# Attentional factorization machine on 8 cores: how many row gathers are in flight at once

## The chip, the cores and the metric

The kernel runs on all 8 cores of one Trainium2 chip (two dies, cores 0 to 3 and 4 to 7). The cores share nothing: each takes an eighth of the batch, with its own copy of the tables. Time is that of the slowest core, in microseconds of the device.

## The reference

4096 examples have 40 fields each; each field is an index into a table of 100,000 rows. `V_table` has rows of K = 64 floats, `lin_table` one float. For each example:

```
embd = V_table[x]                                   # 40 x 64
pw[i,j] = embd[i] * embd[j]                         # all 40 x 40 pairs, 64 long
scores[i,j] = relu(pw[i,j] @ W1 + b1) @ W2 + b2
probs = softmax(scores, over j)
weighted = sum over i, j of probs[i,j] * pw[i,j]
y = sigmoid(sum of lin_table[x] + weighted @ Wf + bf)
```

All is float32.

## The kernel before

A core has 512 examples: two groups g of two halves h of 128. An example is a partition when its rows are gathered. The host lays the table out twice as rows of 65 floats, `lin_first` (linear value, then the 64) and `lin_last`, and one gather brings one field of one half: 128 rows of 260 bytes, one to each partition. A group needs 40 x 2 = 80 gathers, r = 0 to 79; gather r brings field r // 2 of half r % 2 into `raw`. The two groups make 160, all issued by POOL (line 257), in order. Gather r of group 1 is counted as 80 + r where all 160 are counted through.

Four fields make a block, so a group has ten blocks m, and block m is complete with gathers 8m to 8m+7. TensorE **turns** a block (line 275): four transposes of 128x128 bring the fields into the layout with K and half on the partitions, and ScalarE copies the result to `et` (line 372).

The pairs are worked off in 52 **steps** per group, s = 0 to 51 for group 0 and 52 to 103 for group 1. Most steps cross one block with another (16 pairs at once); "near" and "far" steps hold the pairs within a block or in two neighbouring ones. In a step VectorE forms the products (line 445; in a near step lines 450 to 452, in a far step 455), TensorE multiplies them with W1 (line 323, 16 matmuls), ScalarE applies bias and relu (line 407), and TensorE multiplies that with W2 (line 338, 8 matmuls, one step later). The products of step s may run up to four steps ahead of TensorE. Block m of group 0 is first used at `FIRST[m]`: steps 0, 2, 4, 8, 12, 18, 24, 33, 41 for m = 1 to 9. Its turn stands in TensorE's order behind the W1 matmuls of an earlier step: blocks 0 and 1 ahead of all, then blocks 2 to 9 at steps 1, 3, 7, 10, 15, 20, 29, 37. The ten blocks of group 1 are turned at steps 47, 48, 50, 52, 56, 60, 64, 68, 72, 76. This order is written out by hand in `TURNS`; each engine runs its instructions in order.

After each 16 steps the scores collected are staged by ScalarE and turned by TensorE (line 285), and VectorE places them in `table` (lines 511 to 526). From step 78 on, TensorE also forms Gram matrices of `et` (line 309), and at the end come softmax, the weighted sum, and the output.

What POOL waits for ahead of a gather, in order: group 1's index list (loaded by SP); for r = 4 to 55 of group 0 (`SINGLY`), that gather r-1 has landed; for some r (`ASKED_AT`), that TensorE has worked off a given step: in group 0 r = 32, 36, ..., 76 ask for all ahead of steps 1, 3, 4, 6, 8, 10, 12, 14, 17, 19, 22, 24; in group 1 r = 4e asks for all ahead of step 26 + 2e. Landing is counted by one semaphore per block, `rows_there[g][m]`, which every gather of the block raises by 16. Three others wait for a block's full count: TensorE ahead of its turn, VectorE in `linear_part`, and SP, which loads group 1's indices and the later constants when block 2 of group 0 is there.

Of the kernel before, what the change touches and what calls it, by code (L numbers as in the profile page):

```python
# [27 lines left out]
HALVES = 2  # L28
FPC = BANK // P
# [5 lines left out]
HRING = 4  # L35
ZRING = 2
GRAM_ROWS = 12
SINGLY = (4, 56)


def steps_of(blocks):
# [21 lines left out]

def attentional_fm(nc, x_idx, lin_first, lin_last, W1, b1, W2, b2, Wf, bf, sorting, out):
    G, _, FH = x_idx.shape
    F = FH // HALVES
    K = W1.shape[0]
    ROW = K + 1
    BLOCKS = F // FPC
# [8 lines left out]
    with ExitStack() as ctx:  # L78
# [3 lines left out]
        def sem(name):  # L82
            return ctx.enter_context(nc.semaphore(name))
# [40 lines left out]
        slot_zero = sem("slot_zero")  # L124
        slot_ready = sem("slot_ready")
        idx_loaded = [sem(f"idx_loaded{g}") for g in range(G)]
        rows_there = [[sem(f"rows{g}_{m}") for m in range(BLOCKS)] for g in range(G)]
        turned = sem("turned")
        emptied_act = sem("emptied_act")
        emptied_dve = sem("emptied_dve")  # L130
# [31 lines left out]
        def units_before(step):  # L162

            return len([1 for g, k, _ in UNITS if g * NS + k < step])
# [33 lines left out]
        def turn_bank(n):  # L198
            return TURN_BANKS[n % 2]
# [19 lines left out]
        @block.sync  # L219
        def _(sp):  # L220
            def twice(t, columns):

                return bass.AP(tensor=t.tensor, offset=0, ap=[[0, HALVES], [columns, K], [1, columns]])

            sp.dma_start(idx[:, 0, :], x_idx[0]).then_inc(idx_loaded[0], 16)
            sp.dma_start(w1[:], twice(W1, K)).then_inc(w_loaded, 16)
            sp.dma_start(b1_col[:], twice(b1, 1)).then_inc(w_loaded, 16)
            sp.dma_start(w2_col[:], twice(W2, 1)).then_inc(w_loaded, 16)

            sp.wait_ge(rows_there[0][2], 16 * FPC * HALVES)  # L230
            for g in range(1, G):
                sp.dma_start(idx[:, g, :], x_idx[g]).then_inc(idx_loaded[g], 16)
            sp.dma_start(sorter[:], sorting).then_inc(more_loaded, 16)
            sp.dma_start(b2_col[:], b2.rearrange("(a o) -> a o", o=1).to_broadcast([P, 1])).then_inc(more_loaded, 16)
            sp.dma_start(wf_col[:], twice(Wf, 1)).then_inc(more_loaded, 16)
            sp.dma_start(bf_col[:], bf.rearrange("(a o) -> a o", o=1).to_broadcast([P, 1])).then_inc(more_loaded, 16)

            sp.wait_ge(y_ready, 1)
            sp.dma_start(out.rearrange("(c p) -> c p", p=P), y_rows[:]).then_inc(stored, 16)
            sp.wait_ge(stored, 16)  # L240

        @block.gpsimd
        def _(pool):
            nc.gpsimd.memset(ident[:], 0.0).then_inc(id_zero, 1)
            pool.wait_ge(id_zero, 1)
            nc.gpsimd.affine_select(out=ident[:], in_=ident[:], compare_op=ALU.not_equal, fill=1.0, base=0,
                                    pattern=[[-1, P]], channel_multiplier=1).then_inc(id_ready, 1)
            for g in range(G):
                pool.wait_ge(idx_loaded[g], 16)
                for r in range(FH):  # L250
                    if g == 0 and SINGLY[0] <= r < SINGLY[1]:

                        pool.wait_ge(rows_there[g][(r - 1) // (FPC * HALVES)], 16 * ((r - 1) % (FPC * HALVES) + 1))
                    if (g, r) in ASKED_AT:

                        pool.wait_ge(z_done, units_before(ASKED_AT[g, r]))
                    nc.gpsimd.indirect_dma_start(  # L257
                        out=raw[:, g, r // HALVES, ROW * (r % HALVES):ROW * (r % HALVES + 1)], out_offset=None,
                        in_=(lin_first, lin_last)[r % HALVES],
                        in_offset=bass.IndirectOffsetOnAxis(ap=idx[:, g, r:r + 1], axis=0)).then_inc(  # L260
                            rows_there[g][r // (FPC * HALVES)], 16)

        @block.tensor
        def _(pe):
            def bank_free(n):

                if n >= 2:
                    pe.wait_ge(emptied_act if by_act(ORDER[n - 2]) else emptied_dve, emptied_count(n - 2))

            def turn_fields(n):  # L270
                _, g, m = ORDER[n]
                bank_free(n)
                pe.wait_ge(rows_there[g][m], 16 * FPC * HALVES)
                for j in range(FPC):
                    mm = nc.tensor.transpose(ps[:, turn_bank(n), P * j:P * (j + 1)], raw[:, g, FPC * m + j, 1:1 + HALVES * K],  # L275
                                             ident[:])
                mm.then_inc(turned, 1)

            def turn_scores(n):
                _, g, b = ORDER[n]  # L280
                bank_free(n)
                pe.wait_ge(more_loaded, 16 * N_MORE)
                pe.wait_ge(scores_staged, g * NB + b + 1)
                for j in range(FPC):
                    mm = nc.tensor.matmul(ps[:, turn_bank(n), j:BANK:FPC], stage[:, P * j:P * (j + 1)], sorter[:], start=True,  # L285
                                          stop=True)
                mm.then_inc(turned, 1)
# [56 lines left out]
            for n in turns_at(-1, ("et",)):  # L344
                turn_fields(n)
            pe.wait_ge(w_loaded, 16 * N_WEIGHTS)
            pe.wait_ge(slot_ready, HALVES)
            for s in range(G * NS):
                hidden(*divmod(s, NS))
                for n in turns_at(s, ("block",)):  # L350
                    turn_scores(n)
                for n in turns_at(s, ("et",)):
                    turn_fields(n)
                parts = turns_at(s, ("gram",))
                if parts:
                    gram_part(*parts)
                for n in turns_at(s, ("dot",)):
                    turn_dots(n)
                if s > 0:
                    scores(*divmod(s - 1, NS))  # L360
# [68 lines left out]
        def _(dve):  # L429
# [28 lines left out]

            def linear_part(g):
                for m in range(BLOCKS):  # L460
                    dve.wait_ge(rows_there[g][m], 16 * FPC * HALVES)
                nc.vector.tensor_reduce(linear[:, HALVES * g:HALVES * (g + 1)],
                                        raw[:, g, :, 0:HALVES * ROW:HALVES * ROW - 1].rearrange("p f h -> p h f"), AX_X,
                                        ALU.add).then_inc(lin_done, 1)
# [111 lines left out]
            for s in range(LAST + 1):  # L576
                product(s)
                if s == FIRST[BLOCKS - 1] + 2:
                    linear_part(0)
                if s == NEXT_AT[BLOCKS - 1] + 2:  # L580
                    linear_part(1)
                for n in turns_at(s - AHEAD, ("block",)):
                    keep_scores(n)
                for n in turns_at(s - AHEAD, ("gram",)):
                    if not by_act(ORDER[n]):
                        keep_gram(n)
                for n in turns_at(s - AHEAD, ("dot",)):
                    keep_dots(n)
                n = s - GRAM_AT - 1
                if 0 <= n < len(GRAM_PARTS):  # L590
                    scale_part(n)
                if s == NS + 8:
                    soft_start(0, 0)
                if s == NS + 10:
                    soft_start(0, 1)
                if s == NS + 17:
                    soft_total(0, 0)
                if s == NS + 19:
                    soft_total(0, 1)
# [25 lines left out]
def build_program(shapes):  # L625
    nc = bass.Bass("TRN2", target_bir_lowering=False)
    args = [nc.dram_tensor(n, shape, dt, kind="ExternalInput").ap() for n, (shape, dt) in shapes.items()]
    groups = shapes["x_idx"][0][0]
    args.append(nc.dram_tensor("y", (groups * HALVES * P,), F32, kind="ExternalOutput").ap())
    attentional_fm(nc, *args)  # L630
    return nc
# [20 lines left out]
```

## Time and profile before

| | |
|---|---|
| median of 3 runs | 558.53 us (558.14 to 558.67) |
| the profiled execution | 558.29 us |
| its span, core 1, the slowest | 556.7 us |
| spans of cores 0 to 7 | 550.2, 556.7, 556.5, 554.5, 548.3, 548.7, 549.5, 550.2 us |
| busy on core 1 | PE 72%, VectorE (DVE) 57%, ScalarE (ACT) 45%, GpSimd (POOL) 39% |
| DMA | 6411 packets, 6.13 MB, 5.34 MB of them by the gathers |

The page divides the span into 40 slices of 13.9 us; each digit is the busy share in tenths. The chain is the path of waits followed back from the last instruction. "Granted clock" (PEclk) is TensorE's clock as a share of full speed. Rows are of core 1 unless another core is named.

### The profile page before, as it was taken

The numbers are of one execution on the slowest core, as the hardware profiler recorded it, in microseconds if no ns is written. First come the engines' busy times: TensorE is split into PE (matmuls) and PEld (weight loads), VectorE is DVE, ScalarE is ACT, GpSimd is POOL, SyncE is SP. The second block draws the span as 40 slices with busy tenths as digits, with TensorE's granted clock in tenths as the row PEclk, the third lists the DMA queues.
The fourth block names the chain that finished last, engine by engine and source line by source line (L and its number), as shares of the span: only waits on it lengthen the run. The fifth ranks groups of instructions, "written<-read, shape, count | busy, mean of one in ns | idle before, by whom it ended". The sixth has DMA issues, their size and how long they took to land.

```text
span 556.7 us, 9667 instructions; the slowest of 8 cores (548.3 to 556.7 us)
## 1 busy us (share of the span) xinstructions
PE 401.2 (72%) x3721; PEld 130.5 (23%) x3721; DVE 315.5 (57%) x309; ACT 252.2 (45%) x257; POOL 218.5 (39%) x166
## 2 busy tenths in 40 slices
PE   0003251556274799999999899999999979999800
PEld 0001010111021222222222232223236635344200
DVE  0003030515063576667665365999988876777696
ACT  0101221242334366575664464787765535555612
POOL 4323333323233888888888357884000000000000
PEclk9999757595778788888888788999999989999965
DMA  1000010000000000100111001000000000000000
GB/s 17 10 12 10 10 18 10 11 12 8 13 11 10 18 18 19 21 18 19 22 19 24 14 16 20 14 17 11 1 2 4 4 2 4 1 1 1 1 1 0
DMA packets 6411, 6.13 MB, mean 11 GB/s; under 512 B 3676, under 2 KB 3808, under 8 KB 6368
## 3 DMA queue, kind: packets, MB, share of 16 engines
q0 software_dynamic: 5120, 5.34, 5.2%
q8 instruction: 32, 0.52, 0.4%
q1 hardware_dynamic: 1248, 0.19, 0.2%
q14 instruction: 11, 0.09, 0.1%
HBM read 5.51 MB, written 0.00 MB: 10 GB/s over the span
## 4 chain that ended last, share of the span: by engine, by line
PE 57%; DMA 25%; issue 9%; DVE 6%; another core or an unknown queue 1%; ACT 1%; POOL 1%; POOLq 0%; DVEq 0%; ACTq 0%
PE ps L323 32%; PE ps L338 16%; DMA raw<-lin_last,idx 13%; DMA raw<-lin_first,idx 12%; PE ps L309 4%; PE ps L295 2%; PE ps L275 1%; PE ps L285 1%; DVE dot L553 1%; ACT hid L407 1%; DVE summed L555 1%; DVE mx L538 1%; DVE total L546 1%; POOL raw L257 1%
## 5 line engine op out<-in xcount | busy, mean ns | idle before, releaser
L445 DVE TENSOR_TENSOR prod<-et 128x2048 f32<-128x2048 f32 x90 | 203.7, 2288 | 188.8 <-ACT et L372 148.4
L407 ACT ACTIVATE hid<-ps,b_col 128x1024 f32<-128x1024 f32 x206 | 221.8, 1117 | 146.7 <-PE ps L323 137.1
L323 PE MATMUL ps<-prod,w 64*64 64x512 f32 x1648 | 227.3, 671 | 10.8 <-DVE prod L445 7.4
L257 POOL DMA_INDIRECT raw<-lin_first,idx x80 | 118.3, 1479 | 89.7 <-DMA raw<-lin_last,idx 59.5
L257 POOL DMA_INDIRECT raw<-lin_last,idx x80 | 99.4, 1243 | 73.4 <-DMA raw<-lin_first,idx 55.6
L338 PE MATMUL ps<-hid,w_slot 128*32 128x512 f32 x824 | 127.2, 674 | 0.7 <-ACT hid L407 0.4
L323 PEld LDWEIGHTS ps<-prod,w 64*64 64x64 f32 x1648 | 57.9, 144 | 177.9 <-issue 176.8
L275 PE MATMUL ps<-ident,raw 128*128 128x128 f32 x80 | 16.9, 348 | 113.3 <-DMA raw<-lin_last,idx 113.3
L372 ACT COPY et<-ps 128x512 f32<-128x512 f32 x20 | 11.7, 583 | 93.5 <-PE ps L275 89.2
L275 PEld LDWEIGHTS ps<-ident,raw 128*128 128x128 f32 x80 | 10.9, 172 | 130.2 <-issue 130.2
L338 PEld LDWEIGHTS ps<-hid,w_slot 128*32 128x32 f32 x824 | 17.3, 112 | 65.8 <-issue 63.5
L309 PEld LDWEIGHTS ps<-scaled,et 64*40 64x40 f32 x1024 | 25.6, 192 | 8.3 <-issue 8.3
L309 PE MATMUL ps<-scaled,et 64*40 64x40 f32 x1024 | 25.1, 258 | 2.9 <-DVE table L520 2.9
L365 PE MATMUL ps<-ident,prob 128*4 128x128 f32 x1 | 0.4, 371 | 24.8 <-ACT prob L426 24.8
L473 DVE TENSOR_SCALAR scaled<-et,wf_col 128x960 f32<-128x960 f32 (+1 forms) x11 | 14.2, 1287 | 2.4 <-ACT et L372 2.4
L481 DVE COPY raw<-ps 104x480 f32<-104x480 f32 (+1 forms) x11 | 7.1, 642 | 13.1 <-PE ps L309 13.1
L393 ACT ACTIVATE table<-table 128x800 f32<-128x800 f32 (+2 forms) x8 | 6.7, 866 | 17.1 <-DVE table L541 17.1
L450 DVE TENSOR_TENSOR prod<-et 128x1024 f32<-128x1024 f32 x10 | 12.2, 1220 | 3.5 <-PE ps L323 3.5
L488 DVE COPY dot<-ps 128x320 f32<-128x320 f32 x20 | 9.4, 492 | 8.3 <-PE ps L295 8.3
L372 ACT ACT_TABLE_LOAD x1 | 1.3, 1283 | 23.8 <-PE ps L275 23.8
L295 PEld LDWEIGHTS ps<-ident,raw 104*128 104x128 f32 x80 | 9.7, 205 | 8.1 <-issue 8.1
L380 ACT COPY raw<-ps 104x480 f32<-104x480 f32 (+1 forms) x11 | 6.0, 546 | 12.1 <-PE ps L309 12.0
(36 smaller groups left out, 122.7 us busy)
## 6 DMA issues: line engine op xcount, KB each, us to landing
raw<-lin_first,idx POOLq DMA_INDIRECT x80, 2.4
raw<-lin_last,idx POOLq DMA_INDIRECT x80, 2.4
idx<-x_idx SPq DMA_DIRECT2D x2, 40.0 KB, 1.8
sorter<-sorting SPq DMA_DIRECT2D x1, 64.0 KB
w<-W SPq DMA_DIRECT2D x1, 32.0 KB
b_col<-b SPq DMA_DIRECT2D x2, 0.5 KB
w_col<-W SPq DMA_DIRECT2D x1, 0.5 KB
wf_col<-Wf SPq DMA_DIRECT2D x1, 0.5 KB
```

The source lines that it names most:

```text
L257: nc.gpsimd.indirect_dma_start(out=raw[:, g, r // HALVES, ROW * (r % HALVES):ROW * (r % HALVES + 1)], out_offset=None, in_=(lin_first, lin ...
L275: mm = nc.tensor.transpose(ps[:, turn_bank(n), P * j:P * (j + 1)], raw[:, g, FPC * m + j, 1:1 + HALVES * K], ident[:])
L295: mm = nc.tensor.transpose(ps[:, turn_bank(n), P * j:P * j + GP], gram[h][0:GP, FPC * q + j:P * F:F], ident[0:GP, 0:GP])
L309: mm = nc.tensor.matmul(ps[GSTEP * g:GSTEP * g + F, turn_bank((first, second)[h]), F * r:F * (r + 1)], et[half, g, b + r:F * P:P], scaled[ ...
L323: mm = nc.tensor.matmul(ps[K * xy:K * (xy + 1), 2 * (u % ZRING) + h, :], w1[half, :], prod[half, (g * NS + k) % RING, q, :], start=True, s ...
L338: mm = nc.tensor.matmul(ps[32 * c:32 * c + 32, SCORE_BANKS[number % 2], :], w2_slot[:, 32 * t:32 * t + 32], hid[:, u % HRING, BANK * h:BAN ...
L372: nc.scalar.copy(et[:, g, BANK * m:BANK * (m + 1)], ps[:, turn_bank(n), :]).then_inc(emptied_act, 1)
L407: nc.scalar.activation(hid[:, u % HRING, :], z, ACT.Relu, bias=b1_col[:, 0:1]).then_inc(hid_ready, 1)
L445: ins = nc.vector.tensor_tensor(to.rearrange("p q (i x) -> p q i x", i=FPC), one.unsqueeze(1).to_broadcast([P, CHUNKS, FPC, P]), other.uns ...
L450: nc.vector.tensor_tensor(to[:, 0:2], both, both, ALU.mult)
L473: nc.vector.tensor_scalar(scaled[:, n % 2, :, 0:rows, :], et[:].rearrange("p g (f b) -> p g b f", b=P)[:, :, b:b + rows, :], wf_col[:, 0:1 ...
L488: nc.vector.tensor_copy(dot[:, :, h, FPC * q:FPC * (q + 1), :], src).then_inc(emptied_dve, 1)
```

## The change

POOL waits ahead of a gather until the gather two before it has landed, for all 160, but for the first eighteen of group 0 (2 + `FREE`), which wait for no landing; before, gathers 4 to 55 of group 0 waited for the one right before, and all others for none. The waits of `ASKED_AT` stay. Since two gathers may now be in flight at once, each block's landings are counted by two semaphores, one per half, so that a count names one gather; whoever waits for a block waits for both.

```diff
-SINGLY = (4, 56)
+IN_FLIGHT = 2
+FREE = 16
@@
-        rows_there = [[sem(f"rows{g}_{m}") for m in range(BLOCKS)] for g in range(G)]
+        rows_there = [[[sem(f"rows{g}_{m}_{h}") for h in range(HALVES)] for m in range(BLOCKS)] for g in range(G)]
@@ SP
-            sp.wait_ge(rows_there[0][2], 16 * FPC * HALVES)
+            for h in range(HALVES):
+                sp.wait_ge(rows_there[0][2][h], 16 * FPC)
@@ POOL
-                    if g == 0 and SINGLY[0] <= r < SINGLY[1]:
-                        pool.wait_ge(rows_there[g][(r - 1) // (FPC * HALVES)], 16 * ((r - 1) % (FPC * HALVES) + 1))
+                    if r >= IN_FLIGHT + FREE * (g == 0):
+                        e = r - IN_FLIGHT
+                        pool.wait_ge(rows_there[g][e // (FPC * HALVES)][e % HALVES], 16 * (e // HALVES % FPC + 1))
                     if (g, r) in ASKED_AT:
                         pool.wait_ge(z_done, units_before(ASKED_AT[g, r]))
                     nc.gpsimd.indirect_dma_start(
@@
-                            rows_there[g][r // (FPC * HALVES)], 16)
+                            rows_there[g][r // (FPC * HALVES)][r % HALVES], 16)
@@ TensorE, turn_fields (VectorE's linear_part alike)
-                pe.wait_ge(rows_there[g][m], 16 * FPC * HALVES)
+                for h in range(HALVES):
+                    pe.wait_ge(rows_there[g][m][h], 16 * FPC)
```

The first two gathers of group 1 wait for no landing either, since the count starts anew there (`r >= 2`).

## Rows read from the trace of the kernel before

**Rows 1.** The page: busy time, tenths of two engines, and GB/s, in 40 slices.
```profile
PE 401.2 (72%) x3721; PEld 130.5 (23%) x3721; DVE 315.5 (57%) x309; ACT 252.2 (45%) x257; POOL 218.5 (39%) x166
PE   0003251556274799999999899999999979999800
POOL 4323333323233888888888357884000000000000
GB/s 17 10 12 10 10 18 10 11 12 8 13 11 10 18 18 19 21 18 19 22 19 24 14 16 20 14 17 11 1 2 4 4 2 4 1 1 1 1 1 0
```

**Rows 2.** The page: the chain that ended last, by engine.
```profile
PE 57%; DMA 25%; issue 9%; DVE 6%; another core or an unknown queue 1%; ACT 1%; POOL 1%; POOLq 0%; DVEq 0%; ACTq 0%
```

**Rows 3.** The chain in order of time: start us, us, what.
```profile
10.70 2.33 DMA raw<-lin_first,idx
13.79 2.41 DMA raw<-lin_last,idx
...
181.54 2.46 DMA raw<-lin_last,idx
...
205.91 2.27 PE ps L323 x16
...
209.37 2.27 PE ps L323 x16
...
365.15 1.88 PE ps L323 x16
368.02 1.88 PE ps L323 x16
```

**Rows 4.** POOL's timeline, second and fourth gather: start, us, ..., [idle before].
```profile
5.11 0.94 POOL L257 DMA_INDIRECT raw<-lin_last,idx  x1 [0.27 <-issue]
...
7.54 0.94 POOL L257 DMA_INDIRECT raw<-lin_last,idx  x1 [0.27 <-issue]
```

**Rows 5.** TensorE's timeline, 0 to 190 us: turns (L275) and products (L323).
```profile
22.64 1.09 PE L275 MATMUL ps<-ident,raw 128*128 128x128 f32 x4 [22.64 <-DMA raw<-lin_last,idx]
...
102.21 1.09 PE L275 MATMUL ps<-ident,raw 128*128 128x128 f32 x4 [17.12 <-DMA raw<-lin_last,idx]
...
116.75 1.95 PE L323 MATMUL ps<-prod,w 64*64 64x512 f32 x16
129.09 1.09 PE L275 MATMUL ps<-ident,raw 128*128 128x128 f32 x4 [10.39 <-DMA raw<-lin_last,idx]
...
155.96 1.09 PE L275 MATMUL ps<-ident,raw 128*128 128x128 f32 x4 [13.06 <-DMA raw<-lin_last,idx]
...
184.13 1.09 PE L275 MATMUL ps<-ident,raw 128*128 128x128 f32 x4 [10.83 <-DMA raw<-lin_last,idx]
```

**Rows 6.** Groups of POOL, 184 to 350 us: count, busy us, mean ns, idle before.
```profile
L257 POOL DMA_INDIRECT raw<-lin_first,idx x44 | 74.8, 1701 | 25.8 <-PE ps L323 15.2 <-issue 10.5
L257 POOL DMA_INDIRECT raw<-lin_last,idx x44 | 55.3, 1256 | 11.9 <-issue 11.6 <-PE ps L323 0.3
```

**Rows 7.** POOL's timeline at 363 us, where VectorE has no gap.
```profile
363.43 1.93 POOL L257 DMA_INDIRECT raw<-lin_last,idx  x1 [0.27 <-PE ps L323]
365.62 1.93 POOL L257 DMA_INDIRECT raw<-lin_first,idx  x1 [0.27 <-issue]
```

**Rows 8.** TensorE's timeline: the last turn of group 1.
```profile
407.17 0.66 PE L275 MATMUL ps<-ident,raw 128*128 128x128 f32 x4
```

**Rows 9.** Windows, core 1 then core 3: busy by engine, PEclk, DMA share, GB/s.
```profile
193.00:353.00 160.00, 156.34 (x1045) 38.75 (x1048) 100.13 (x106) 94.44 (x93) 123.18 (x86) 0.81 0.10 19
354.00:411.00 57.00, 57.00 (x476) 15.57 (x472) 53.82 (x49) 45.24 (x48) 25.12 (x14) 1.00 0.05 10
...
188.00:290.00 102.00, 98.42 (x812) 25.72 (x804) 77.33 (x74) 71.12 (x71) 88.78 (x50) 1.00 0.09 18
```

**Rows 10.** The chain between 300 and 316 us, ScalarE's two waits.
```profile
303.87 2.46 another core or an unknown queue
...
306.99 4.51 another core or an unknown queue
```

More of the change, by code:

```diff
@@ L460, in linear_part @@
                 for m in range(BLOCKS):
-                    dve.wait_ge(rows_there[g][m], 16 * FPC * HALVES)
+                    for h in range(HALVES):
+                        dve.wait_ge(rows_there[g][m][h], 16 * FPC)
                 nc.vector.tensor_reduce(linear[:, HALVES * g:HALVES * (g + 1)],
```

## The prediction

> **What bounds the kernel now.** I read the page first, then the chain of waits, then the timeline of POOL, TensorE and VectorE in the first 190 us, and last the windows with the granted clock. On the page PE is busy for 72% of the span, but its row of tenths starts almost empty, while POOL moves along at three tenths [rows 1]. The chain puts 25% on DMA [rows 2]. In order of time, these DMAs are a ladder of single gathers, one after the other, from 7.54 us to 184.00 us, and after it the chain is TensorE alone [rows 3]. So the kernel has two parts with two bounds: up to 184 us the gathers, behind that PE.
>
> The ladder's step is 3.16 us (10.70 to 13.79 to 16.97): 2.39 us from issue to landing and 0.77 us until POOL issues the next. The four gathers ahead of it, which wait for nothing, start every 1.21 us, 0.94 busy and 0.27 between, and the fourth still lands 2.39 us after its issue [rows 3, 4]. TensorE takes a block of four fields when its eight gathers have landed: the turns of blocks 0 to 6 are seven, the first at 22.64 us, those of blocks 3 to 6 at 102.21, 129.09, 155.96 and 184.13 [rows 5], each some 0.14 us after the last landing (181.54 + 2.46 = 184.00). I call the last of these T6. From T6 to the end are 556.65 - 184.13 = 372.5 us.
>
> **The change, part by part.** *Eighteen gathers in place of four go without a wait.* At 1.213 us each, r7 starts at 5.11 + 6 x 1.213 = 12.39 and r15 at 22.09. Nothing in the trace shows eighteen behind each other in the waited part, but from r56 on gathers wait for none and POOL sends 44 + 44 in 153.9 us (130.1 busy, 0.27 between each), 1.75 us each, while the bytes moved stand at 18 to 24 GB/s against 10 to 13 in the ladder [rows 1, 6]: the queue takes them as fast as they come. So block 0 lands at 14.8 (before 22.5), block 1 at 24.5 (before 48.1). Had the queue needed 3.16 us for each, block 1 would land at 5.11 + 15 x 3.16 = 52; had it nothing to add, 24.5. I take 24.5, the start of the stream being the nearest row.
>
> *Two in flight.* A gather now waits for the one before the last, so a pair takes 3.16 us, 1.58 each, if nothing is in POOL's way. VectorE is: where it runs without a gap, a gather's 0.94 us become 1.93 and they start every 2.20 us (363.43, 365.62) [rows 7]. The wait itself then costs nothing: a gather issued in 1.93 us lands 1.45 later, and 3.38 + 0.77 is 4.15, under two times 2.20. Block by block, 1.58 where VectorE is idle and 2.20 beside its products:
> - Block 2 (r16 to r23): r16 at 23.3 and r17 at 24.5 free, then three pairs, 34.0 + 2.4 = 36.4, and 1 us for the products of steps 0 and 1: 37.4 (before 73.85).
> - Block 3: four pairs are 12.64; the products that follow block 2's turn hit three of the eight, + 2.5: 52.5 (before 102.1).
> - Blocks 4, 5 and 6: each turn is followed by 9 to 14 us of products, so half or more of eight gathers at 2.20, the rest at 1.58: some 15 each, 67.5, 82.5 and 98.
>
> *What is late next.* TensorE. From turn 3 it needs 16.5 us until it is ready for turn 4 (102.21 to 116.75 + 1.95), from turn 4 13.8, from turn 5 17.3, all with a cold start in them [rows 5]. So T3 = 52.6, T4 = the later of 67.6 and 69.1, T5 = the later of 82.6 and 82.9, T6 = the later of 98.1 and 100.2. From block 4 on the rows and TensorE are about even, so gathers faster still would bring nothing more, and slower ones cost their delay once.
>
> [...]
>
> *The asks (waits for z_done) stay.* Only the landing waits of r56 to r159 are new. They cost nothing at 1.58 to 2.20, as above. The asks hold POOL if TensorE lags: r52 asks for step 9's products to be through, at some 80, and POOL comes to it at 86; r60 for step 13's, at 94, and it comes at 103. No hold, margins of 6 to 9 us.
>
> *Group 1's rows.* Their first ask is met at about 222 in the trace (step 21's products start at 205.91, step 26 is four steps of 3.46 and its own 2.27 later) [rows 3], 138 after the change. Eighty gathers at 2.20 land by 138 + 176 + 3 = 317. The last is wanted by the turn at 407.17, moved to 407.17 - 83.9 = 323 [rows 8]. At the 1.75 of the ungated stretch they are there by 281. So even the slow end holds, by 6 us.
>
> *More semaphores, one more wait each on SP, PE and VectorE.* They are passed when the rows are there; SP loads group 1's indices at 38 in place of 74, wanted at 138, and the sorter, wanted at step 17. Nothing.
>
> **The sum.** Own time of the profiled execution 558.29 = span 556.65 + 1.64. The part up to T6 shrinks by 184.13 - 100.2 = 83.9: span 472.7. Two things inside the rest may move. First, the granted clock: 0.81 from about 193 to 353, then 1.00 [rows 9], a step 3.46 us (205.91 to 209.37) and then 2.87 (365.15 to 368.02) [rows 3]. That stretch costs 160 x (1 - 2.87 / 3.46) = 27.3 us. It begins some 9 us into the dense work; moved to between 62 and 95, up to 38 us of it lie ahead of T6, where TensorE has waits to lose: between 0 and 38 x 0.17 = 6.5 back, I take 2. Second, core 1 pauses for 2.46 + 4.51 = 7.0 us at steps 47 and 48, ScalarE released by what the profile doesn't name [rows 10]; core 0 ends at 550.2 with hardly any of it. Whether it comes again can't be read; bounds 0 and 7.0 back, I take 3.5. Span 472.7 - 2 - 3.5 = 467.2, time 468.8, which I round to 469. The profiled time is 0.24 below the median of 558.53, which is nothing here.
>
> **Rivals.**
> 1. *The clock stays at 0.81.* For it: the load grows denser and starts earlier. Against: the trace lets go at 353 with PE at 100% and VectorE too. Price: about 160 us of dense work now run at 1.00 behind 353 [rows 9] and would take 0.2 more, + 32: 469 + 32 = 501. The Trainium skill ("TensorE: Matmul & The Clock Gate", The HAM clock gate) has this rule: with three cores of a die in dense matmuls, the die goes to 13/16 and holds there while the load lasts. The fall to 0.81 agrees, the release doesn't. 10%.
> 2. *No such stretch, or a short one*, as on core 3, at 1.00 from 188 to 290 [rows 9]: up to 27 back, 442 to 455. But cores of one die differed, and the slowest core counts. 6%.
> 3. *Group 1's rows are late.* Two in flight loses its slot beside dense products: at 2.6 us each the last lands at 138 + 208 + 3 = 349, 26 after it is wanted: 495. It begins at (323 - 138) / 80 = 2.3. For it: the gathers' mean of 1.70 us on one table [rows 6] hides single ones far above 1.93. Against: the 2.20 of the densest stretch. 8%.
> 4. *Slower: the landings don't overlap.* If two in flight land one behind the other, or a wait for the one before the last returns no sooner, all 142 waited gathers take 3.16, also the 104 from r56 on that now run free at 1.75. The last lands at 24.5 + 142 x 3.16 + 2.4 = 476, and the 149.5 us from the turn at 407.17 to the end follow: 627. It decides from (407 - 27) / 142 = 2.7 us for each. Against it: the fourth free gather's 2.39 and the 1.75. 4%.
> 5. *The change hardly does what it says*, because the asks hold POOL to TensorE's pace: blocks 4 to 7 would then each come some 5 us late, 490. Margins of 6 to 9 speak against it. 4%.
>
> **How the numbers follow.** The forecast has 68%, its own range 459 to 481 (both optional terms gone or full, 5 us on T6). Rival 1 and 3 reach to 501, rival 2 down to 442; I take 454 to 500, which leaves out about two in ten. Faster by over 0.2% (1.1 us, what a measurement of this kernel can tell from none): all but rival 4 and a remainder, 95%; within it 1%; slower 4%.
>
> **What would show it.** POOL's first 18 gathers 1.21 us apart; turns of blocks 1, 3 and 6 near 24.7, 53 and 100; pairs of gathers at 3.2 to 4.4 us; DMA's share in the chain down from 25% to about 10; 0.81 for some 160 us; no wait of the turns for DMA behind T6, the group 1 turns included; the last turn near 322. Wrong if T6 is above 110, if a turn of group 1 waits for rows, if gathers land later than 4 us after issue, or if the clock is 0.81 at the end.

## The result, and the profile after

The kernel with the change takes 485.76 us (three runs: 484.82, 485.76, 492.31) against 558.53 before: a ratio of 0.869 [0.8665, 0.8715]. Forecast were 469 us and a range of 454 to 500. The profiled execution took 484.82 us; its slowest core is core 2 with a span of 483.2 us, the others lie between 472.0 and 482.3. (Some executions, such as the one of 492.31, run at a lower granted clock on one or both dies; comparisons leave them out.)

The page of core 2 after, in the lines that answer to [rows 1] and [rows 2]: busy time, tenths of PE, POOL and the granted clock, GB/s, all in 40 slices (here of 12.1 us), and the chain by engine.

```profile
PE 374.7 (78%) x3721; PEld 127.0 (26%) x3721; DVE 315.1 (65%) x309; ACT 251.2 (52%) x257; POOL 242.9 (50%) x166
...
PE   0055397979999999993887957978999799999600
...
POOL 5776577678787878867677866773000000000000
PEclk9998788988999999997799879988999899999955
...
GB/s 23 25 19 25 19 17 18 19 17 15 18 12 18 15 17 14 14 19 15 19 18 18 12 21 14 18 19 8 3 4 3 3 3 1 1 1 1 1 0 0
...
PE 43%; issue 20%; DMA 14%; POOL 14%; DVE 7%; ACT 1%; POOLq 0%; DVEq 0%; ACTq 0%
```

PE is dense from the tenth slice on (109 us), where it was from the fifteenth (195 us). POOL runs at five to eight tenths without a break up to 330 us, and the chain gives POOL and the DMAs the same share, with 20% "issue", time in which an engine waits for nothing that the profile names. So the gathers still bound a good part of the kernel; before, POOL had 1% of the chain.

The timeline of TensorE on core 2: turns of blocks 3 and 6 of group 0, and of blocks 0, 2, 3, 6 and 9 of group 1 (start, us, ..., idle before and what ended it). They answer to [rows 5, 8].

```profile
55.95 1.08 PE L279 MATMUL ps<-ident,raw 128*128 128x128 f32 x4 [6.59 <-DMA raw<-lin_last,idx]
...
105.41 1.08 PE L279 MATMUL ps<-ident,raw 128*128 128x128 f32 x4 [3.27 <-DMA raw<-lin_last,idx]
...
205.18 0.66 PE L279 MATMUL ps<-ident,raw 128*128 128x128 f32 x4
...
216.50 0.63 PE L279 MATMUL ps<-ident,raw 128*128 128x128 f32 x4 [0.37 <-DMA raw<-lin_last,idx]
231.59 1.09 PE L279 MATMUL ps<-ident,raw 128*128 128x128 f32 x4 [9.58 <-DMA raw<-lin_last,idx]
...
283.56 1.09 PE L279 MATMUL ps<-ident,raw 128*128 128x128 f32 x4 [6.05 <-DMA raw<-lin_last,idx]
...
332.76 0.63 PE L279 MATMUL ps<-ident,raw 128*128 128x128 f32 x4 [2.32 <-DMA raw<-lin_last,idx]
```

T6 came from 184.13 to 105.41. From there all is fast up to 205.18; then every turn from block 2 of group 1 on is released by a landing. Behind the last turn next to nothing has changed: 483.2 - 332.76 = 150.4 us, 149.5 before.

The windows of core 2 after, columns as in [rows 9], and the waits of its turns and of POOL (total us, times, longest):

```profile
112.00:176.00 64.00, 63.84 (x529) 17.16 (x522) 52.22 (x59) 46.67 (x46) 52.01 (x29) 1.00 0.08 16
205.00:333.00 128.00, 98.90 (x750) 28.00 (x747) 77.52 (x81) 72.09 (x75) 89.07 (x61) 0.91 0.10 17
```
```profile
PE ps L279 <- DMA raw<-lin_last,idx: 68.0, 14, 15.2
...
POOL raw L260 <- DMA raw<-lin_first,idx: 17.8, 17, 1.4
...
POOL raw L260 <- DMA raw<-lin_last,idx: 14.3, 12, 2.1
POOL raw L260 <- PE ps L327: 4.5, 5, 1.2
```

In the dense stretch the clock was granted in full, where on core 1 before it was 0.81 for 160 us [rows 9]. Between 205 and 333 PE is busy for 98.90 of 128 us. The landing wait shows as 32.1 us on POOL in 29 visible waits; the asks (POOL waiting for PE) as 4.5.

And the place where the stream is slowest: POOL and then VectorE of core 2 after, at 134 us.

```profile
134.31 2.57 POOL L260 DMA_INDIRECT raw<-lin_first,idx  x1 [0.30 <-issue]
137.19 2.57 POOL L260 DMA_INDIRECT raw<-lin_last,idx  x1 [0.30 <-issue]
...
133.78 2.29 DVE L449 TENSOR_TENSOR prod<-et 128x2048 f32<-128x2048 f32 x1 [0.58 <-PE ps L327]
136.65 2.29 DVE L449 TENSOR_TENSOR prod<-et 128x2048 f32<-128x2048 f32 x1 [0.58 <-PE ps L327]
```

A step is 2.87 us, 2.29 of it a product of VectorE and 0.58 its gap. One gather gets by per step, and its 0.94 us of work is stretched over 2.57: it starts in a product and ends 0.81 us after that product's end, 0.23 us into the next one. Where VectorE has no gap at all [rows 7], a gather was done every 2.20 us, about one for each product (six of them took 13.29 us there). It is not so everywhere: of the 159 spacings between the gathers of core 2, 18 are of this size, and 80 of its 160 gathers still take some 0.94 us.

### The profile page after: what moved, and what is told of

The parts are those of the page before. It is cut to its first block, busy times and chain, and to the rows that moved or that the text cites. A ratio compares the mean times of both kernels' runs of the same rounds, so it can differ in the third digit from the quotient of the medians.

```text
span 483.2 us, 9796 instructions; the slowest of 8 cores (472.0 to 483.2 us)
## 1 busy us (share of the span) xinstructions
PE 374.7 (78%) x3721; PEld 127.0 (26%) x3721; DVE 315.1 (65%) x309; ACT 251.2 (52%) x257; POOL 242.9 (50%) x166
## 4 chain that ended last, share of the span: by engine, by line
PE 43%; issue 20%; DMA 14%; POOL 14%; DVE 7%; ACT 1%; POOLq 0%; DVEq 0%; ACTq 0%
PE ps L327 22%; POOL raw L260 14%; PE ps L342 11%; DMA raw<-lin_first,idx 8%; DMA raw<-lin_last,idx 6%; PE ps L313 5%; PE ps L299 2%; DVE dot L558 1%; DVE prod L449 1%; PE ps L279 1%; PE ps L289 1%; DVE summed L560 1%; DVE mx L543 1%; DVE total L551 1%; ACT hid L411 0%
## 5 line engine op out<-in xcount | busy, mean ns | idle before, releaser
L449 DVE TENSOR_TENSOR prod<-et 128x2048 f32<-128x2048 f32 x90 | 203.4, 2286 | 104.1 <-ACT et L376 50.8
L327 PE MATMUL ps<-prod,w 64*64 64x512 f32 x1648 | 211.7, 630 | 9.8 <-DVE prod L449 8.9
L260 POOL DMA_INDIRECT raw<-lin_first,idx x80 | 122.4, 1530 | 51.0 <-issue 21.3
L260 POOL DMA_INDIRECT raw<-lin_last,idx x80 | 119.8, 1497 | 36.2 <-issue 27.3
L342 PE MATMUL ps<-hid,w_slot 128*32 128x512 f32 x824 | 117.9, 639 | 0.4 <-ACT hid L411 0.4
L327 PEld LDWEIGHTS ps<-prod,w 64*64 64x64 f32 x1648 | 56.3, 137 | 164.2 <-issue 162.0
L391 ACT ACTIVATE stage<-ps,b_col 128x512 f32<-128x512 f32 x8 | 5.5, 687 | 18.1 <-PE ps L342 18.1
```

Of the source, the lines that this page charges most:

```text
L260: nc.gpsimd.indirect_dma_start(out=raw[:, g, r // HALVES, ROW * (r % HALVES):ROW * (r % HALVES + 1)], out_offset=None, in_=(lin_first, lin ...
L327: mm = nc.tensor.matmul(ps[K * xy:K * (xy + 1), 2 * (u % ZRING) + h, :], w1[half, :], prod[half, (g * NS + k) % RING, q, :], start=True, s ...
L342: mm = nc.tensor.matmul(ps[32 * c:32 * c + 32, SCORE_BANKS[number % 2], :], w2_slot[:, 32 * t:32 * t + 32], hid[:, u % HRING, BANK * h:BAN ...
L449: ins = nc.vector.tensor_tensor(to.rearrange("p q (i x) -> p q i x", i=FPC), one.unsqueeze(1).to_broadcast([P, CHUNKS, FPC, P]), other.uns ...
```

## The experiments

All of them are compared with the kernel before on the chip on which they ran (558 to 562 us there). "The kernel after" is the one with the change. Times are medians.

**e1: only the free start.** The kernel before, `SINGLY = (4, 56)` made `(18, 56)`.

> The kernel before with only one part of the change: eighteen gathers of group 0 go free in place of four (SINGLY from 18 on), one in flight up to gather 55, none held from 56 on. Theory S (up to block 6 the stream of gathers is the bound, so each gather that starts 1.95 us sooner moves the rest of the ladder): 14 x 1.95 = 27 us less than before, about 531, turn of block 6 at 157 in place of 184. Rival: TensorE needs as long anyway from block 3 on, and less than 15 us are left.

Measured: 533.2 against 560.1, 26.9 us less. T6 was 159.79 on core 0. The first 14 gathers that no longer wait give what they save in the ladder, and nothing more.

**e5: only two in flight.** The kernel after with

```
-FREE = 16
+FREE = 2
```

> The changed kernel with FREE = 2: two in flight everywhere, but only four gathers free, as before the change. Theory S (the changed kernel is bound by the stream up to its last gather at 330): the 14 gathers come 0.37 us later each, 5 us, and all of it reaches the end: 491. Rival P (as predicted, TensorE is even with the rows from block 4 on): at most 2 us, 487.

Measured: 489.4 against 560.1 (0.874). The turn of block 6 came at 109.93 on core 6, the last at 337.58: 4.5 and 4.8 later than on core 2 of after (each the slowest core of its run), the whole of it kept to the end. So two in flight bring nearly all; the free start, worth 27 us where one gather is in flight, is worth some 4 on top of them, which is no more than the executions of after differ by (481 to 487 in the control).

**e4: each large product in two halves.** The same work of VectorE, with a seam in the middle of each product (some 6 us dearer: the halves keep VectorE busy for 209.7 us, the whole products for 203.4):

```
-    ins = nc.vector.tensor_tensor(to..., one..., other..., ALU.mult)          # 128x2048
+    cut = CHUNKS // 2
+    for c in range(0, CHUNKS, cut):                                           # 128x1024 each
+        ins = nc.vector.tensor_tensor(to[:, c:c + cut]..., one..., other[:, c:c + cut]..., ALU.mult)
```

> The changed kernel with each product of a cross step (line 449, 2.29 us) formed by two instructions of half the size, about 1.22 us each. Theory L (a gather gets past a product only between two VectorE instructions, so in the dense stretch one goes through per step of 2.87 us): two per step now, the rows of group 1 are there in time, no wait of its turns for DMA, last turn near 302 and the end near 455. Rival W (the wait for the gather before the last holds POOL): no gain above 5 us, 481 to 490. Second rival: VectorE, now 2.44 of 2.87 us busy, becomes the bound, 490 or more.

Measured: 465.0 (463.4 to 468.9), 21 us less than after. The groups of POOL over the whole span, first after, then with halves (count, busy us, mean ns, idle before), and the last turn of core 2 with halves:

```profile
L260 POOL DMA_INDIRECT raw<-lin_first,idx x80 | 122.4, 1530 | 51.0 <-issue 21.3
L260 POOL DMA_INDIRECT raw<-lin_last,idx x80 | 119.8, 1497 | 36.2 <-issue 27.3
```
```profile
L260 POOL DMA_INDIRECT raw<-lin_first,idx x80 | 106.2, 1328 | 55.0 <-issue 24.4 <-DMA raw<-lin_first,idx 11.7 <-DMA raw<-lin_last,idx 11.3
L260 POOL DMA_INDIRECT raw<-lin_last,idx x80 | 105.8, 1322 | 41.7 <-issue 28.6 <-DMA raw<-lin_last,idx 9.1 <-DMA raw<-lin_first,idx 4.1
```
```profile
312.22 0.63 PE L279 MATMUL ps<-ident,raw 128*128 128x128 f32 x4 [1.89 <-DMA raw<-lin_last,idx]
```

The gathers spend 30 us less in POOL, and the last turn is at 312.22 on core 2 in place of 332.76. Making VectorE's work no shorter, but interruptible, made the kernel faster; hence the product's length is a cost of the gathers.

**e8: no products at all.** Left out: the products of every step but the first ones; VectorE writes one column in their place.

> Left out of the changed kernel: the cross, near and far products of all steps but the first ones (VectorE writes one column of the product buffer in their place, so TensorE and ScalarE do their full work on stale products). Theory G (a product of VectorE keeps a gather from being written, so that one gather gets by between two products): with the products gone the gathers run at 1.6 us each, which is 0.94 busy + 0.27 to be sent, and every second one held by the landing of 3.2 us for a pair; r159 is sent at about 160 x 1.6 + 10 = 265 us and no turn after step 56 waits for rows. Rival Q (the DMA queue or the rows' memory sets the pace, not VectorE): the gathers stay at 2.0 each and r159 at about 325 us.

Measured: 443.4 us. The same two groups, the turns' wait, and the turns of blocks 0 and 9 of group 1, on core 4:

```profile
L260 POOL DMA_INDIRECT raw<-lin_first,idx x80 | 80.0, 1001 | 67.5 <-issue 27.2 <-PE ps L327 16.5 <-DMA raw<-lin_first,idx 14.6
L260 POOL DMA_INDIRECT raw<-lin_last,idx x80 | 78.1, 976 | 47.1 <-issue 38.7 <-DMA raw<-lin_first,idx 5.8 <-DMA raw<-lin_last,idx 2.6
```
```profile
PE ps L279 <- DMA raw<-lin_last,idx: 31.3, 4, 15.4
...
200.88 0.66 PE L279 MATMUL ps<-ident,raw 128*128 128x128 f32 x4
...
291.88 0.66 PE L279 MATMUL ps<-ident,raw 128*128 128x128 f32 x4
```

Without VectorE beside it a gather is 0.94 us nearly every time, and in group 1 they are sent 1.75 us apart in the mean (theory G had 1.6); r159 goes at 273.6 us, no turn of group 1 waits, and from the turn of block 0 of group 1 to the last are 91.0 us (200.88 to 291.88) where after has 127.6. Rival Q is refuted.

**e12: four in flight, products whole.** The landing counts are split by r % 4 in place of r % 2, and `IN_FLIGHT = 4`.

> The changed kernel with four gathers in flight in place of two, its products undivided. Theory G (in the dense stretch a gather is written only in the gap between two products of VectorE, one for each gap): four in flight remove the landing waits but not the lock, so from step 20 on there is still one gather per step and, on a die without ScalarE pauses, r159 is sent at 315 us or later and the last turn comes at 320 to 333 us, where halved products with four in flight had it at 279 us. Rival W (the wait for the landing of the gather two before set the pace): the last turn comes at 280 to 295 us there without any cut of the products. The other die is expected late by its ScalarE pauses in both.

Measured: 486.3 against 558.4, no gain; but the dies come apart. On die 1 (cores 4 to 7) the spans are 442.6 to 449.9 and the last turn comes at 292.5 to 299.9; die 0 has 479.4 to 485.1. Core 7 at 123 us, then its turns of block 6 and of the last block:

```profile
123.08 2.61 POOL L260 DMA_INDIRECT raw<-lin_last,idx  x1 [0.27 <-issue]
125.95 2.60 POOL L260 DMA_INDIRECT raw<-lin_first,idx  x1 [0.27 <-issue]
...
94.24 0.66 PE L279 MATMUL ps<-ident,raw 128*128 128x128 f32 x4
...
292.46 0.87 PE L279 MATMUL ps<-ident,raw 128*128 128x128 f32 x4 [2.76 <-DMA raw<-lin_last,idx]
```

Theory G is right that the one gather per step stays (2.61 and 2.60 in a row), and wrong in its number: it had the last turn at 320 or later. In the median of die 1 the last turn is 30 us sooner than after (297.9 in place of 327.6), and T6 7 us sooner (94.5 in place of 101.5). Such stretches are only part of the way; in the rest it was the wait for the landing that held the stream.

**e10: both, halves and four in flight.**

> The changed kernel with each large product in two halves, and four gathers in flight in place of two. Theory G: with the halves, what is left between the gathers is the landing wait, 4 to 8 us in each 16 gathers; with four in flight it goes, a gather costs about 1.75 us, r159 is sent by 290 us in place of 312, the turns of the second group wait for nothing, and the last turn comes at about 302 us: 453 us. Rival Q: the time stays at the 465 us of two halves with two in flight. A third outcome is that four in flight is already a burst that stops ScalarE for 25 us or more on cores 1 to 3, as without a limit: 480 us or more.

Measured: 482.6 in the median, with the two dies further apart than in any other: cores 0 to 3 have 428.8, 427.8, 428.6 and 428.2, and cores 4 to 7 have 466.8 to 480.5. On the first die no turn of group 1 waits, the last is at 278.78 (core 1), and from block 0's turn of group 1 to it are 91.0 us again:

```profile
187.78 0.66 PE L279 MATMUL ps<-ident,raw 128*128 128x128 f32 x4
...
278.78 0.66 PE L279 MATMUL ps<-ident,raw 128*128 128x128 f32 x4
```

So, in the median over the four cores of the die without pauses (e4, e12 and e10 ran on three different chips), the last turn is at 328 with neither, 306 with halves alone, 298 with four alone and 279 with both: the cost of the products (21) and that of the landing wait (30) overlap by only 2.

The other die is held by something that the forecast had met as a 7 us pause [rows 10]: ScalarE stands still with its input ready. First core 5 of e10, then its turn of block 2, which the faster die had at 36 to 37:

```profile
35.58 1.11 ACT L411 ACTIVATE hid<-ps,b_col 128x1024 f32<-128x1024 f32 x1 [9.08 <-remote]
49.42 1.11 ACT L411 ACTIVATE hid<-ps,b_col 128x1024 f32<-128x1024 f32 x1 [12.73 <-remote]
...
52.70 1.11 PE L279 MATMUL ps<-ident,raw 128*128 128x128 f32 x4
```

TensorE's products for the second of them were through at 38.9 us. In the kernel after the same pauses stand on cores 1 and 3, and for 1.8 us on core 0 (core 1: 35.31 with 8.73 idle, 43.41 with 6.98), early, and TensorE makes them good while it waits for rows.

**e2: no landing wait from r56 on**, as before the change.

> The changed kernel, but gathers from 56 of group 0 on, and all of group 1, wait for no landing, as before the change. Theory W (the new waits cost where VectorE idles: pairs of 3.2 us in place of 2.5, some 6 pairs in each of eight starved blocks): 8 to 25 us less, 461 to 478, and the last turn ahead of 325. Rival L (VectorE's products alone set POOL's pace, one gather a step of 2.87 us): the same within 3 us, 485.

Measured: 488.2, scattered from 477 to 510. Cores 4 to 7: last turn at 304 to 309, spans 454 to 459. Cores 0 to 3: a pause at steps 48 to 50. Core 1, ScalarE, POOL and VectorE:

```profile
235.63 0.69 ACT L391 ACTIVATE stage<-ps,b_col 128x512 f32<-128x512 f32 x1 [24.39 <-remote]
...
232.36 0.94 POOL L260 DMA_INDIRECT raw<-lin_first,idx  x1 [0.27 <-issue]
233.58 0.94 POOL L260 DMA_INDIRECT raw<-lin_last,idx  x1 [0.27 <-issue]
242.33 0.94 POOL L260 DMA_INDIRECT raw<-lin_first,idx  x1 [7.80 <-remote]
...
236.96 2.29 DVE L449 TENSOR_TENSOR prod<-et 128x2048 f32<-128x2048 f32 x1 [33.69 <-issue]
```

From 202 to 234 us POOL sends a gather every 1.21 us, and ScalarE comes back 1.1 us after the last of them, 24.39 us after its last work. VectorE forms no product from 203.3 to 236.96 us either, so that a pause also lets the gathers run fast; what is cause and what is effect this row doesn't tell. The landing wait from r56 on, which by the forecast cost nothing, costs some 22 us on one die (its median last turn is at 306.0, after at 327.6); on the other, taking it away is paid for by the pause.

**e11: quarters and three in flight.**

> The changed kernel with each large product in four quarters and three gathers in flight, which takes most of the landing waits (5 to 7 us in each 16 gathers) away. Without ScalarE pauses the last turn comes at about 282 us: 433 us. If the pauses of one die grow already with three in flight (with four that die was 46 us behind the other), 450 to 480 us.

Measured: 484.0. Die 1 at 426.4 to 429.6, die 0 at 462.9 to 480.3. With the third gather in flight the pauses are already 18 to 38 us per core of die 0 (quarters with two in flight: 0.4 to 17 on the die that has them).

**e14: halves, four in flight, and a pace.** Ahead of gathers 16 to 55 and 80 to 127, `nc.gpsimd.memset(filler[:], 0.0)` on a tile of its own.

> Halved products and four gathers in flight, as before in this form, with one more thing: ahead of gathers 16 to 55 and 80 to 127 GpSimd fills a 128x256 tile that nobody reads, which is 0.3 to 0.5 us, so that where VectorE leaves them free the gathers are sent 1.6 to 1.7 us apart and not 1.21. Theory R (ScalarE's pauses on one die come from the rate of the gathers): the pauses go or shrink, both dies end near each other with the last turn at about 285 to 300 us, and the time is 440 to 455 us. Theory C (they come from more than two gathers in flight): one die stays some 40 us behind the other, with the turn of block 2 at 48 us or later there, and the time is 475 us or more.

Measured: 488.0; die 1 at 431.9 to 433.7, die 0 at 454.1 to 488.1, the turn of block 2 at 53.58 on core 1. That is theory C's picture, core 0 (454.1) apart. But the filler made 1.44 us of 1.21, not the 1.6 to 1.7 meant, so a still slower pace isn't excluded.

**e9: quarters, two in flight.**

> The changed kernel with each large product in four quarters. Theory G: three more gaps between products in each step, but VectorE pays about 0.07 us for each piece more; two gathers per step already get by with halves, so quarters bring little: 460 to 468 us. Rival Q: the halves helped by something other than the gaps, and quarters are no better than the changed kernel less their cost: 486 or more.

Measured: 464.0, ratio 0.827 [0.8195, 0.8338], the fastest with e4, from which it can't be told. The mean gather is shorter still (POOL's gathers 186 us busy on core 2, 212 with halves), but each core has one to three gathers of 4 to 12.4 us. POOL and VectorE of core 2:

```profile
118.71 12.36 POOL L260 DMA_INDIRECT raw<-lin_last,idx  x1 [2.09 <-DMA raw<-lin_first,idx]
...
117.51 15.37 DVE L451 TENSOR_TENSOR prod<-et 128x512 f32<-128x512 f32 x25
```

Beside 25 quarters without a gap a gather could be held for 12.36 us, over some twenty seams; with whole or halved products no core had one above 4.

**e7: without the asks.**

> The changed kernel without its asks for the steps: only the limit of two in flight holds the gathers. If the asks cost nothing, as forecast: the same time within 4 us, the POOL waits for TensorE (4.5 us in all) gone and r159 within 5 us of 330. Rival A (asks hold the stream where it could run ahead): r159 comes 10 us or more earlier and the time is 10 us or more shorter.

Measured: 482.3 and 483.8 us in the executions compared; in the profiled one, 482.3, core 2 has r159 at 327.35 (330.23 with asks), the last turn at 329.98. The asks cost nothing, as forecast.

**The control.** The kernel after, beside e8, e9 and e10.

> The changed kernel itself, beside the other kernels of this call. It should come out at 0.869 of the kernel before, with the granted clock at 1.00 from step 10 to the last turn, one gather per step of about 2.87 us in the dense stretch, and the last turn at about 333 us.

Measured: 486.7, ratio 0.863 [0.850, 0.876], the last turn at 325.7 to 334.1 over the eight cores, no stretch of 0.81 on any.

## Why the prediction was right, and where it was not

The time lies in the range, 17 us above the forecast, and it was not met for the reasons given: two errors, of 27 us one way and of 37 us the other, cancelled, which is luck. By the prediction's own signs it was wrong, as turns of group 1 waited for rows. By its steps, against a span forecast of 467.2 and 483.2 measured:

- *Eighteen free gathers, two in flight, T6.* The mechanism held, and the ladder is gone. Block 1's turn was at 25.09 (24.7 forecast), block 3's at 55.95 (53), T6 at 105.41 (100.2): + 5.2.
- *New waits from r56 on cost nothing.* Wrong. The argument looked only at the densest place, where a gather lands before its turn comes anyway. Wherever VectorE leaves a gap, the pair's 3.2 us are longer than two gathers; e2 puts these waits at some 22 us of the last turn, and e12 the limit of two as a whole at some 30.
- *Dense pace 2.20.* Right as an average (r80 to r159 went in 171.7 us, 2.17 each), but by luck, as it is made up otherwise: 2.87 beside products with one gap per step, less where VectorE idles, and landing waits between. The row from which 2.20 came [rows 7] is the gapless stretch.
- *Group 1's rows from 138 on.* This step failed outright, and by numbers that stood in the text. 138 is when the ask is met. But POOL was forecast at r60 at 103 us, and 20 more gathers at 2.20 put r80 at 147, so that r159 would have landed at 147 + 179 = 326, past the 323 at which it was wanted. The ask and the stream were never compared. Measured: r80 at 158.53, the last landing at 332.6.
- *The granted clock.* The stretch of 0.81, taken over at 27.3 - 2, did not come (rival 2, 6%), nor did the late pause. From T6 core 2 took 99.8 us to block 0's turn of group 1, and at full clock, without a wait, 91.0 more lead to the last turn (e8, e10): 190.8 us, where 217.5 were forecast: - 26.7. That two gathers are in flight is not what kept the clock up: in e1, where from r56 on gathers wait for no landing, as before, it is 1.00 from 170 to 250 us on all eight cores. The Trainium skill ("TensorE: Matmul & The Clock Gate", The HAM clock gate) has a die at 13/16 once three of its cores are in dense matmuls; with PE busy for 62.6 to 63.8 of 64 us on all eight cores from 112 to 176 us, and the clock at 1.00 on each, the trace doesn't agree here.
- *Rows wanted and rows there.* At full clock the last block was wanted at 205.18 + 91.0 = 296.2 and landed at 332.6: + 36.6. This is rival 3 (8%), whose threshold of 2.3 per gather assumed the start at 138.
- *The tail*, + 0.9.

467.2 + 5.2 - 26.7 + 36.6 + 0.9 = 483.2. Two rivals of 6 and 8% both occurred and cancel but for 10 us. They aren't independent: with the rows as the bound, a faster clock gives TensorE nothing but longer waits, so the clock's 27 us were lost as they came. The sentence that "even the slow end holds, by 6 us" should have been the centre of the range and not its margin.

The prediction's reading of the row of GB/s [rows 1] was off, without harm: from r56 on it shows 14 to 24, not 18 to 24.

The reading of [rows 7], that products hold up a gather, is borne out further: e8 takes the products away, and a gather's mean goes from 1.51 to 0.99 us; with halves it is 1.33. The Trainium skill ("SBUF — State Buffer", Who interferes with whom) tells of a probe in which a VectorE `tensor_tensor` did not stall a DMA, and infers that such an instruction leaves the descriptor generation of GpSimd alone; for these gathers the traces don't agree. The same section has a VectorE instruction with two SBUF inputs contend with a GpSimd instruction that reads SBUF. A gather here takes its indices from SBUF (`idx`); whether that read is what waits, no run shows.

What stays open: what ScalarE waits for in its pauses, and why the stretch of 0.81 stood before and not after. The pauses come on one die of a chip, are there before the change too (3 to 33 us per core), and grow from 0 to 17 us per core of that die with two in flight to 16 to 55 with three or four; in e2 the longest ends 1.1 us after a burst of gathers without a limit. Whether the number in flight or the rate decides was tried only between 1.21 and 1.44 us.

## What to carry to other kernels

For a stream of transfers that several waits gate, work out the arrival of the last item from the stream's own start and pace, and compare each gate with it; a gate that is met isn't a start. An operation that uses POOL beside VectorE has no price of its own: read it beside long products, beside short ones and beside none, and consider cutting the products (here 21 us for 6 us of extra VectorE time). More transfers in flight should be judged by all dies: with halves and four in flight the better die ran 428 us, and the kernel took 483.

## What the runs showed of the hardware that was not expected

- A gather beside a 128x2048 product that runs in 2.29 us with gaps of 0.58 takes 2.57 us and gets by once per step; alone it takes 0.94. In the mean of all 160 gathers: 1.51 with whole products, 1.33 with halves, 0.99 with none.
- Very short seams don't help reliably: one gather took 12.36 us beside 25 quarter products of 0.6 us in a row.
- ScalarE stood still for up to 24.39 us, with its input ready, while gathers without a landing limit were sent; this was on one die, and the other die of the same chip showed none.
- The stretch of 0.81 of [rows 9] was in no core's trace of the kernel after, though TensorE is dense there from 109 us on. In the kernel before it was not the same for the cores of a die either: from 188 to 290 us cores 0 and 1 had 0.82, cores 2 and 3 had 1.00.
